# Attention and low-rank FFN on 8 cores: the first score pairs reordered with early casting DMAs and full down weights in PSUM, and the out projection in high and low fp32r parts

### What does this kernel compute?

```python
q, k, v = x @ Wq.T, x @ Wk.T, x @ Wv.T           # 256 x 512, 256, 256
q, k = rope(rms(q)), rope(rms(k))                 # k, v scattered into and gathered from pages
o = softmax(mask(q @ k_all.T * SCALE)) @ v_all    # window 256, so 3 tiles of 128 keys a query tile
x1 = o @ Wo.T                                     # 256 x 512 by 512 x 512
y1 = x1 @ dequant(w_up) + b_up + x1 @ up_a @ up_b         # 512 -> 2048
y2 = relu(y1) @ dequant(w_down) + b_down + relu(y1) @ dn_a @ dn_b
out = x + y2
```

### What does the change do?

It reorders the stretch around the first scores: both first pairs' scores are issued together, 3 dummy matmuls are left of 15, the fourth tile of keys and the second tile of queries are transposed a round or so later, rope's rotation is one instruction with the sign folded into the sine table, and works in place in PSUM. The casting DMAs of the low-rank weights are issued earlier on GpSimd's queue, and the low part of upB is formed once in a folded 68-row tile and spread by eight DMAs. The output projection takes high and low fp32r parts of both operands, made by ScalarE (wo_high), GpSimd (wo_low) and VectorE (turned_low). From step 5 on, the full down weights are written to two PSUM banks instead of SBUF.

```diff
-FULL_ROUNDS, HIGH_ROUNDS, LOW_ROUNDS = [9, 11, 13, 15, 18, 20, 21], [16, 16, 17, 18, 20, 21], [19, 20]
+FULL_ROUNDS, HIGH_ROUNDS, LOW_ROUNDS = [9, 11, 13, 15, 18, 20], [16, 16, 17, 18, 20, 21], [19, 20]
+TURNED_ROUNDS, OUT_ROUNDS = [10, 14, 18, 20], [9, 10, 11, 12]
...
-        upB_raw = sb("upB_raw", [P, F], F32, e)
+        folded = [sb(f"folded{n}", [P, F // FOLDS], dt, e) for n, dt in (("raw", F32), ("high", F32R), ("low", F32R))]
...
+        wo_low = sm_("wo_low", [P, KD, D], F32R)
+        wo_high = sm_("wo_high", [P, KD, D], F32R)
         o_rows = [sm_(f"o_rows{i}", [P, HH * HD]) for i in range(HALVES)]
-        oS = sm_("oS", [P, KD, T])
+        oS = [sm_(f"oS{p}", [P, KD, T], F32R) for p in "HL"]
...
             sp.dma_start(s_dn[:], s_dn_in).then_inc(scales_in, 16)
             for j in range(EARLY):
...
+            sp.wait_ge(q_ready, TT)
+            sp.wait_ge(new_idx, 2)
+            sp.dma_start(wo_raw[:], wo).then_inc(wo_in, 16)
...
-            sp.dma_start(wo_raw[:], wo).then_inc(wo_in, 16)
             for j in range(EARLY, SLOTS):
                 load_step(j)
+            sp.dma_start(xo[:], x_own.rearrange("(t p) d -> p t d", p=P)).then_inc(xo_in, 16)
+
+            sp.wait_ge(upB_high, 16)
+            sp.wait_ge(lora_l, UP_B)
+            for c in range(FOLDS):
+                cols, first = slice(c * (F // FOLDS), (c + 1) * (F // FOLDS)), c * FOLDED
+                for row, n in ((low_rows.start, LR), (low_rows.start + LR, FOLDED)):
+                    sp.dma_start(upB[row:row + n, cols].bitcast(F32), folded[2][first:first + n, :].bitcast(F32)).then_inc(upB_low, 16)
...
+            pool.wait_ge(qk_scales, 2)
+            nc.gpsimd.tensor_scalar(sc_sin[:, :, 0:HALF], sc_qk[:, :, 0:HALF], 1.0, 1.0, ALU.mult, ALU.mult).then_inc(sin_scales, 1)
+            nc.gpsimd.tensor_scalar(sc_sin[:, :, HALF:], sc_qk[:, :, HALF:], -1.0, 1.0, ALU.mult, ALU.mult).then_inc(sin_scales, 1)
...
+            cast(folded[1][folds, :], up_fold, fold_high)
+            cast(upB[:], up_b, upB_high)
+            key_sines(2)
             key_factor(2, 4)
             mask_of(0)
-            query_product(qm1, "C", 1, qm1_pool)
-            query_product(qm2, "S", 1, qm2_ready)
+            cast(upA[:], up_a, upA_high)
+            cast(dnA[:], dn_a, dnA_high)
+            cast(dnB[:], dn_b, dnB_high)
...
+            query_product(qm1, "C", 1, qm1_pool)
+            query_product(qm2[1], "S", 1, qm2_pool)
...
+            pool.wait_ge(qm2_pool, 1)
+            a, b, o = [v.rearrange("p (h e d) -> p h e d", h=H, e=2) for v in (qm1[:], qm2[1][:], qrot[:])]
+            nc.gpsimd.tensor_tensor(o, a, b[:, :, ::-1, :], ALU.add).then_inc(qr_pool, 1)
             mask_of(1)
-            for dst, src, done in ((upB, up_b, upB_high), (upA, up_a, upA_high), (dnA, dn_a, dnA_high), (dnB, dn_b, dnB_high)):
-                nc.gpsimd.dma_start(dst[:], src).then_inc(done, 16)
             query_factor(1, 6)
...
+            pool.wait_ge(lora_in, 16 * 2)
+            pool.wait_ge(fold_high, 16)
+            pool.wait_ge(q_rstd, TT)
+            nc.gpsimd.tensor_tensor(folded[2][folds, :], folded[0][folds, :], folded[1][folds, :].bitcast(F32), ALU.subtract).then_inc(lora_l, 1)
+            pool.wait_ge(lora_l, UP_B)
+            for c in range(KD):
+                pool.wait_ge(wo_high_ready, c + 1)
+                nc.gpsimd.tensor_tensor(wo_low[:, c, :], wo_raw[:, c, :], wo_high[:, c, :].bitcast(F32), ALU.subtract).then_inc(wo_low_ready, 1)
...
-            def positions_before():
-                act.wait_ge(masks_dma, 16)
-                act.wait_ge(kv_neg_ready, 1)
-                nc.scalar.activation(steep[:, KQ * P:], steep[:, KQ * P:], ACT.Relu, bias=kv_neg[:]).then_inc(before_ready, 1)
...
-            positions_before()
+            queries_out(1)
             query_high(0)
-            queries_out(1)
-            for t in range(KQ):
-                key_high(t)
+            key_high(0)
+            key_high(1)
+            key_high(2)
...
+
+            def out_weights_high(c):
+                act.wait_ge(wo_in, 16)
+                nc.scalar.activation(wo_high[:, c, :], wo_raw[:, c, :], ACT.Copy).then_inc(wo_high_ready, 1)
...
-                nc.scalar.activation(half_of(slots[j % SLOTS][HIGH], half), half_of(slots[j % SLOTS][FULL], half), ACT.Copy).then_inc(high, 1)
+                nc.scalar.activation(half_of(slots[j % SLOTS][HIGH], half), full_of(j, half), ACT.Copy).then_inc(high, 1)
...
+                if i == LAST_KEYS + 3:
+                    query_high(1)
                 if i < HEADS:
                     exp(i)
-                if i == LAST_KEYS:
+                if i == LAST_KEYS + 1:
                     key_high(KT - 1)
-                if i == LAST_KEYS + 1:
-                    query_high(1)
                 if i in SUM_ROUNDS:
                     k = SUM_ROUNDS.index(i)
                     query_sums(1, range(2 * k, 2 * k + 2))
+                if i in OUT_ROUNDS:
+                    out_weights_high(OUT_ROUNDS.index(i))
...
             def rotate(dst, a, b, heads, done):
 
                 a, b, o = [v.rearrange("p (h e d) -> p h e d", h=heads, e=2) for v in (a, b, dst)]
-                nc.vector.tensor_tensor(o[:, :, 0, :], a[:, :, 0, :], b[:, :, 1, :], ALU.subtract).then_inc(done, 1)
-                nc.vector.tensor_tensor(o[:, :, 1, :], a[:, :, 1, :], b[:, :, 0, :], ALU.add).then_inc(done, 1)
-
-            def query_product(dst, kind, ready, done):
+                nc.vector.tensor_tensor(o, a, b[:, :, ::-1, :], ALU.add).then_inc(done, 1)
+
+            def query_sines():
...
+            def query_cosines():
...
+                nc.vector.tensor_tensor(heads, heads, rope["C"][:, 0:1, :].to_broadcast([P, H, HD]), ALU.mult).then_inc(qm1_ready, 1)
...
-                nc.vector.tensor_tensor(heads(km1[t % 2][:]), heads(kv_bank[t][:, 0:NKV]), rope["C"][:, TT + t:TT + t + 1, :].to_broadcast([P, G, HD]),
-                                        ALU.mult).then_inc(km1_ready, 1)
-
-
-            def key_sines(t):
-                heads = lambda v: v.rearrange("p (g d) -> p g d", g=G)
-                dve.wait_ge(kr_ready, 2 * (t - 1))
-                dve.wait_ge(km2_ready, t)
-                nc.vector.tensor_tensor(heads(km2[t % 2][:]), heads(kv_bank[t][:, 0:NKV]), rope["S"][:, TT + t:TT + t + 1, :].to_broadcast([P, G, HD]),
-                                        ALU.mult).then_inc(km2_ready, 1)
+                heads = kv_bank[t][:, 0:NKV].rearrange("p (g d) -> p g d", g=G)
+                nc.vector.tensor_tensor(heads, heads, rope["C"][:, TT + t:TT + t + 1, :].to_broadcast([P, G, HD]), ALU.mult).then_inc(km1_ready, 1)
...
-                rotate(krot[t % KQ][:], km1[t % 2][:], km2[t % 2][:], G, kr_ready)
+                rotate(kv_bank[t][:, 0:NKV], kv_bank[t][:, 0:NKV], km2[t % 2][:], G, kr_ready)
...
-            token_low(2)
+            dve.wait_ge(masks_dma, 16)
+            dve.wait_ge(kv_neg_ready, 1)
+            nc.vector.tensor_scalar(steep[:, KQ * P:], steep[:, KQ * P:], kv_neg[:, 0:1], 0.0, ALU.add, ALU.max).then_inc(before_ready, 1)
             cosines(1)
             key_cosines(0)
+            token_low(2)
             cosines(0)
-            query_product(qm1, "C", cos_ready, qm1_ready)
             rotate_keys(0)
-            query_product(qm2, "S", sin_ready, qm2_ready)
+            query_sines()
+            token_low(3)
+            query_cosines()
             key_cosines(1)
             rotate_queries()
-            token_low(3)
             scale_keys(0)
             rotate_keys(1)
+            key_cosines(2)
             keep_old_keys(0)
-            key_cosines(2)
-            key_sines(2)
             scale_keys(1)
+            keep_old_keys(1)
             rotate_keys(2)
-            keep_old_keys(1)
             scale_keys(2)
+            key_low(0, slice(0, 1))
             query_low(0)
-            turn_scales(0)
-
-            for m in range(G // 2):
-                for t in range(KQ):
-                    key_low(t, slice(m, m + 1))
+            for t in range(1, KQ):
+                key_low(t, slice(0, 1))
+            for t in range(KQ):
+                key_low(t, slice(1, 2))
...
+            def turned_low(i):
+                t, half = i // 2, i % 2
+                at = slice(t * P, t * P + P)
+                dve.wait_ge(o_out, i + 1)
+                nc.vector.tensor_tensor(oS[1][:, 2 * half:2 * half + 2, at], turned_out(i).rearrange("p (c q) -> p c q", c=2),
+                                        oS[0][:, 2 * half:2 * half + 2, at].bitcast(F32), ALU.subtract).then_inc(o_low, 1)
+
...
-                int_w, full_w = [half_of(slots[j % SLOTS][w], half) for w in (INT, FULL)]
+                int_w, full_w = half_of(slots[j % SLOTS][INT], half), full_of(j, half)
+                if half == 1 and j >= PREP + 2:
+                    dve.wait_ge(low_dn, j - 1)
...
```

(120 more changed lines are left out.)

95 lines of the change are left out of this document (35 added, 60 removed).

### What did one profiled run look like?

One profiled execution on the slowest core, in us unless ns is written; L12 is line 12 of the kernel. 1 busy time (PEld: TensorE's weight loads), 2 busy tenths in 40 slices (PEclk: granted clock), 3 DMA queues, 4 the chain that ended last, 5 costly groups with the idle time before them and its releaser, 6 DMA issues.

```text
span 123.6 us, 2236 instructions; the slowest of 8 cores (121.9 to 123.6 us)
## 1 busy us (share of the span) xinstructions
PE 116.8 (95%) x752; PEld 99.7 (81%) x752; DVE 103.5 (84%) x237; ACT 64.9 (52%) x192; POOL 65.3 (53%) x71
## 2 busy tenths in 40 slices
PE   6899959997999999999999999999999999999990
PEld 6884428885688888889988999999999999988860
DVE  1799559899989676999898879999999999999032
ACT  4010359998587696878833547444444144451000
POOL 3304672888999926996791443333333846531000
PEclk9999999999999999999999999999999999999999
DMA  4899778459999299999960000455455400000004
GB/s 87 190 292 315 221 158 211 152 114 216 337 298 324 74 286 234 347 311 318 323 266 3 0 0 5 162 176 163 142 172 180 174 27 0 0 0 5 0 0 170
DMA packets 6295, 19.94 MB, mean 161 GB/s; under 512 B 747, under 2 KB 1515, under 8 KB 5867
## 3 DMA queue, kind: packets, MB, share of 16 engines
q1 hardware_dynamic: 4972, 15.79, 41.2%
q0 software_dynamic: 1024, 3.80, 11.5%
q10 hardware_dynamic: 288, 0.22, 0.6%
HBM read 19.28 MB, written 0.52 MB: 160 GB/s over the span
## 4 chain that ended last, share of the span: by engine, by line
PE 73%; DMA 10%; POOL 5%; DVE 3%; SPq 2%; ACT 2%; issue 1%; DVEq 0%; POOLq 0%
PE bank L994 48%; DMA wkv_raw<-wkv 10%; PE bank L1139 8%; PE bank L1121 5%; PE bank L1109 5%; PE bank L1011 3%; POOL rstd L367 2%; PE bank L1205 2%; POOL km L374 1%; SPq L293 1%; POOL rope_S L401 1%; DVE xgTL L738 1%; PE bank L1062 1%; ACT xgTH L505 1%; ACT sq L498 1%
## 5 line engine op out<-in xcount | busy, mean ns | idle before, releaser
L452 POOL TENSOR_TENSOR low<-full,high 128x512 fp32r<-128x512 f32 x16 | 21.3, 1335 | 27.6 <-ACT high L583 27.6
L583 ACT ACTIVATE high<-full 128x512 fp32r<-128x512 f32 x32 | 19.5, 631 | 22.4 <-DVE full L927 22.4
L932 DVE TENSOR_TENSOR low<-full,high 128x512 fp32r<-128x512 f32 x16 | 23.9, 1494 | 0.0
L994 PE MATMUL bank<-x1H,high 128*128 128x256 f32 x64 | 18.4, 287 | 0.0
L994 PE MATMUL bank<-x1H,low 128*128 128x256 f32 x64 | 18.0, 281 | 0.0
L994 PE MATMUL bank<-x1L,high 128*128 128x256 f32 x64 | 17.9, 280 | 0.0
L927 DVE SCALAR_TENSOR_TENSOR full<-int,s_up 128x512 f32<-128x512 int32 x16 | 15.8, 986 | 0.0
L994 PEld LDWEIGHTS bank<-x1H,high 128*128 128x128 f32 x64 | 12.1, 189 | 1.0 <-POOL low L452 0.5
L994 PE MATMUL bank<-high,x2H 128*128 128x512 f32 x32 | 12.6, 395 | 0.0
L994 PE MATMUL bank<-high,x2L 128*128 128x512 f32 x32 | 12.6, 394 | 0.0
L994 PE MATMUL bank<-low,x2H 128*128 128x512 f32 x32 | 12.6, 393 | 0.0
(11 more groups left out here) (175 smaller groups left out, 278.5 us busy)
## 6 DMA issues: line engine op xcount, KB each, us to landing
int<-w_steps SPq DMA_DIRECT2D x16, 512.0 KB, 10.6
wkv_raw<-wkv SPq DMA_DIRECT2D x2, 512.0 KB, 11.4
s_up<-s_up_in SPq DMA_DIRECT2D x1, 1024.0 KB, 9.6
upB<-up_b POOLq DMA_DIRECT2D x1, 1024.0 KB, 7.8
wo_raw<-wo SPq DMA_DIRECT2D x1, 1024.0 KB, 8.4
dnA<-dn_a POOLq DMA_DIRECT2D x1, 768.0 KB, 10.3
xT_raw<-xT SPq DMA_DIRECT2D x2, 256.0 KB, 5.1
wq_raw<-wq SPq DMA_DIRECT2D x2, 256.0 KB, 7.1
```

Of the source, the lines that this page charges most:

```text
L452: nc.gpsimd.tensor_tensor(low_w, full_w, high_w.bitcast(F32), ALU.subtract).then_inc(low_up, 1)
L583: nc.scalar.activation(half_of(slots[j % SLOTS][HIGH], half), half_of(slots[j % SLOTS][FULL], half), ACT.Copy).then_inc(high, 1)
L932: nc.vector.tensor_tensor(low_w, full_w, high_w.bitcast(F32), ALU.subtract).then_inc(low_dn, 1)
L994: mm = nc.tensor.matmul(dst, w, m, start=(first and i == 0), stop=(last and i == len(pairs) - 1))
```

### What were the times without the change?

| | |
|---|---|
| measured time, median of 3 | 125.91 us (125.4 to 126.06) |
| profiled execution's own time | 125.43 us |
| span of the profiled core (slowest of 8, 121.9 to 123.6) | 123.6 us |
| busy: PE, DVE, ACT, POOL | 95%, 84%, 52%, 53% |
| chain that ended last: PE, DMA, POOL, DVE | 73%, 10%, 5%, 3% |
| granted TensorE clock, all 40 slices | 9 tenths or more |

### What did the forecast say?

The prediction took TensorE to bound the kernel nearly everywhere. Its terms, 1.3 + 1.1 + 1.1 + 0.3 - 0.8 = 3.0 us saved, gave 122.9 us, range 121.3 to 125.1 us.

### Faster or slower?

The edit cost 7.1% of the run time.

The changed kernel took 136.03 us (133.84 to 137.72, 4 executions) against 125.98 us before in the same set, a ratio of 1.071 (95% interval 1.065 to 1.078). On a second chip it was 135.88 us against 125.65 us. The loss is not equal on all cores. (On the chips of the first and the last set of experiments, some pairs of cores were granted about 0.83 of full clock nearly throughout, in the kernel before as well, whose spans there were 137 us instead of 123 us; in these two sets I compare the spans of cores that had the full clock.)

What follows compares the result with a forecast made beforehand.

Steps and rivals of the forecast that it cites:

- 0.8 us for ScalarE's and VectorE's new work: Attention stretch: VectorE and ScalarE each get about 2 us of new splitting; 0.8 us of new waits charged against the savings.
- Fewer dummy matmuls: Around the first scores: removing dummy matmuls from TensorE saves 1.1 us at the first exponential and 1.1 us at the fourth keys.
- 1.1 us at the first exponential: With both pairs' scores issued first, TensorE continues at 36.45 instead of starting the transposes at 37.58; 1.1 us saved.
- 1.1 us at the fourth keys: The 1.39 us dummy block ahead of the fourth keys' transposes waited for keys that now come later; 1.1 us saved.
- The projection in high and low parts: Output projection: 32 fp32 records (7.1 us) become 48 fp32r products of 0.12 us (5.8 us); 1.3 us saved.
- Before the scores: Stretch before the scores: VectorE loses some work, GpSimd takes one sine product and two DMA issues; 0.3 us saved.
- strongest way to the other side: VectorE and ScalarE fall behind in attention, casting DMAs hold first scores 1 us: 126.6 us; chance of slower 0.06.
- Full down weights in PSUM: Feed-forward steps: relieves VectorE, but TensorE paces these steps, so nothing was counted.

### Why was the prediction wrong?

**The forecast and the outcome.** 122.9 us was forecast, 3 us faster; it came out at 136.0 us, 10 us slower.

**Main cause: the casting transfers moved 7 to 11 us forward, ahead of a load that the score stage now needs.** They carry 2.3 MB and are issued from GpSimd, between 28 and 35 us instead of 39 and 43. The issue of the largest, in the changed kernel (core 1) and before (core 6):

```profile
28.99 0.61 POOL L431 DMA_DIRECT2D upB<-up_b  x1
```

```profile
40.75 0.66 POOL L423 DMA_DIRECT2D upB<-up_b  x1
```

In that stretch the DMA engines were already full (share 1.00 of 29 to 35 us in the kernel before), and they also had the output weights' 1 MB, moved forward from 46 to 47 us. The change also gives this load an earlier first use: ScalarE makes high parts from score round 9 on, where before only the projection needed it. It landed 21 to 24 us after issue, at 49.8 to 53.8 us. ScalarE waited up to 4.5 us for it with the next exponential behind it, TensorE stood for up to 3.7 us, and then had its clock granted at half for up to 20 us, while it was busy all the time. With the casting transfers alone put back, the output weights landed 8.7 us earlier on the mean of the cores, none of 66 core spans at full clock had such a stretch, and the time was that of the kernel before (ratio 1.000, 0.990 to 1.011; the changed kernel itself was not run on that chip). With these transfers as early as in the change but ScalarE's high parts made four rounds later, the stretch was gone as well (129.7 us, no core of 32 below a mean clock of 0.97), so it takes both: the late landing and the early use. With only a wait of ScalarE of 2.3 to 5.1 us for this load added to the kernel before, that kernel took 136.8 us against 125.7 us. The Trainium skill, page "DMA: Bandwidth & Descriptors", section "Issuing engines are not separate DMA queues", says that transfers started by different engines run on the same 16 DMA engines and interleave; the output weights' load landing 8.7 us sooner, with its own queue unchanged, agrees.

**The step that failed: the sum had no term for transfers.** The prediction weighed the early casts only as two issues on GpSimd that might hold the first scores by 1 us, and charged the score stage 0.8 us for ScalarE's and VectorE's new work. The DMA share of 1.00 stood in a row that it used for other engines, and it did not ask which load is needed next. It also priced a wait of TensorE at its length. Here a wait of 3.7 us came with a span 12.4 us longer, while the cores that waited 0.5 us kept their clock in the score stage and were 0.6 to 1.5 us over their spans before. The time is that of the slowest of eight cores, so a wait that drops the clock on one core in eight is paid in full: with the output weights' load put first, 3 of 32 core spans had the stretch, in three of four executions, and the median was still 133.9 us.

**Fewer dummy matmuls: right in itself, mostly absorbed.** The forecast was 1.1 us at the first exponential and 1.1 us at the fourth keys, less 0.8 us for waits: 1.4 us. Without the early casts, TensorE reached the first transposes of probabilities 2.2 us after the first scores, against 3.3 us before, as forecast. But from the first scores to the projection it took 26.6 us on all six full-clock cores of the profile, against 26.7 to 27.3 us before, so only about 0.3 us was left. The chain of waits there (core 2, casts put back) has passed to VectorE:

```profile
54.36 0.52 DVE sm L920
...
55.82 1.68 DVE full L958
57.50 0.47 DVE pt L927
...
58.30 0.67 DVE full L958
...
59.73 1.16 DVE low L964
60.89 1.70 DVE full L958
62.59 0.35 DVE oSL L942
...
62.98 6.60 PE bank L1031 x52
```

From 54.4 us to 63.0 us VectorE's scores, copies, dequantising and low parts follow each other with hardly a gap, and TensorE, relieved, waits for them. In the same kernel it was busy for 18.7 of the 19.8 us from 41 us on, where it had been busy throughout before:

```profile
29.00:35.00 6.00, 5.10 (x34) 3.45 (x32) 5.86 (x21) 4.85 (x19) 4.33 (x8) 1.00 0.99 344
...
41.00:60.80 19.80, 18.71 (x161) 16.73 (x160) 17.70 (x42) 15.61 (x41) 16.61 (x16) 1.00 1.00 308
```

**The projection in high and low parts: forecast 1.3 us, measured 0.4 us.** From its first product to the first low-rank product it took 8.3 us on these six cores, against 8.7 us. The new products are as fast as forecast, 0.12 us each at full clock. The old ones were priced too high: counted from start to start, 24 of the fp32 records took 4.99 us (core 2, 61.95 to 66.94 us), 0.21 us each and not 0.22, so 32 of them against 48 new ones are worth 0.9 us. Of this TensorE loses 0.6 us ahead of the first product that takes the last low part of the turned rows: VectorE makes it late, and 0.86 us pass between two starts that are otherwise 0.24 us apart.

**Before the scores: forecast 0.3 us, measured 0.5 us or less than nothing.** With the casts at their old place the first scores began 0.5 us earlier on the mean of the six full-clock cores (32.6 against 33.1 us, and from 31.7 to 34.2 us among them). With the early casts they began at 33.2 to 33.9 us on all eight profiled cores, 33.5 us on the mean. So the early casts cost 0.9 us here, near the 1 us that the prediction had set aside as its strongest way to the other side. Their issue, 0.68 and 0.61 us on GpSimd, stands ahead of the third key tile's sines, and TensorE waited 0.7 to 1.2 us for that tile. Behind this wait, and with few dummies left, six of eight cores of this profile, and two of eight in the second one of the same kernel, had a short dip to half clock near 35 us. It was about one slice of 3.4 us in all, so by my estimate it cost them some 1.7 us at most.

**Full down weights in PSUM: forecast nothing.** With the casts put back, VectorE's busy time from 100 to 118 us was 7.2 us against 14.2 us before and TensorE stayed busy throughout in both, so nothing came of it. From the first low-rank product to the end took 0.7 us longer than before on the mean (54.4 to 55.5 against 54.0 to 54.2 us). On three of the six cores a part of that is a wait for the small transfers that spread the low part of upB, 0.4 to 1.0 us; the rest is not explained. The longest, on core 3 (in all, times, longest):

```profile
PE bank L1252 <- DMA upB<-foldedlow: 1.0, 1, 1.0
```

Together, on the six full-clock cores: 0.5 + 0.3 + 0.4 - 0.7 = 0.5 us of span, and 0.6 us in the medians of all full-clock spans. So the other parts of the change, without the early casts, bring well under the 3 us forecast, and in the slowest of eight cores nothing that these runs can measure.

### What carries over to other kernels?

Before a transfer is issued earlier, list what else is in flight then and which load is used next: with the DMA share at 1.00 here, 2.3 MB issued earlier from GpSimd made a 1 MB load on SyncE's queue land 8.7 us later. An engine that works in order and touches a late load stalls all that stands behind it, so put the first use of a load after its landing on the slowest core, and look at every core, not only the fastest. Price a wait on TensorE with the half-clock stretch that may follow it, and read savings in TensorE's work only as far as the next engine's chain allows.

### What did the runs show that I had not expected?

- The half clock outlasts the wait by far. On core 1 of the changed kernel TensorE was busy for 20.2 of 20.2 us after 60.8 us, and the full clock came back only at about 74 us, some 3 us after the projection's products had begun (71.1 us); on another core they began at 67.9 us, and the clock was back by 73 us. The score stage's short products and transposes, although without a gap, did not bring it back. The Trainium skill, page "TensorE: Matmul & The Clock Gate", Part 1, has the clock fall after idleness and return with activity. The fall agrees with these traces; of the return they show that TensorE's busy time in a trace, 20.2 of 20.2 us, was not enough for it.
- A wait of 0.5 us left the clock alone in three of three cores of one profile; one of 1.4 us or more, in one piece in the score stage, was followed by the low clock in five of five. In another execution a core with a wait of 1.2 us kept its clock. With ScalarE's high parts made later, all eight cores waited 1.9 us, but in the projection; six had a dip of about one slice behind it and two none, and the clock was back within the projection.
- On two chips a third level appeared, reported as 0.83 over a whole execution and as 0.81 in a window of a core (casts put back, core 4):

```profile
34.00:60.00 26.00, 25.25 (x186) 21.89 (x187) 21.01 (x64) 21.47 (x76) 20.67 (x21) 0.81 0.88 266
```

It came from the sixth slice on, for pairs of cores and not always for a whole die: in that execution cores 4 and 5 had it, 6 and 7 did not. The Trainium skill, same page, section "Seeing it yourself", tells of a peak-current limiter that takes a whole die to 13/16 of the clock. The level agrees; that the whole die falls does not. At that level the saved work of TensorE shows more: core spans were 132.4 us with the casts put back, against 136.9 us before, 4.5 us less where the full clock gave 0.6. That TensorE sets the pace there is my reading; no run isolates it.
